# Combining stage: roots that read sums and variances directly, and a layer norm finished on ScalarE and GpSimd

### Which function is being tuned?

```python
def rmsnorm(x, w):
    return x * jax.lax.rsqrt(jnp.mean(x * x, axis=-1, keepdims=True) + EPS) * w
def layernorm(x, w, b):
    m = jnp.mean(x, axis=-1, keepdims=True)
    v = jnp.mean((x - m) ** 2, axis=-1, keepdims=True)
    return (x - m) * jax.lax.rsqrt(v + EPS) * w + b
...
# out[k]: rmsnorm(h_k, rms_wf) of direction k, with h_k = x_k + mixer_k
o = (out[0] + out[1][:, :, ::-1] + out[2][:, ::-1] + out[3][:, ::-1, ::-1]) / 4.0
return layernorm(o, ln_w, ln_b)
```

### Which lines change?

The roots on ScalarE read the sums of squares (scale 1/C, bias eps) and the variance (bias eps) directly, so two small VectorE instructions per tile for them are gone. VectorE's last layer-norm instruction, (centred x reciprocal) + bias, is replaced by a scaling on ScalarE into a new buffer `xs` and an addition on GpSimd. The order of the VectorE steps is rearranged to suit. The names of buffers and semaphores, which also change, are left out here.

```diff
...
                 def column_sums(n, first, last):
-                    pe.wait_ge(s_x2, n + 1)
+                    pe.wait_ge(s_x2, n + 3)
                     nc.tensor.matmul(p_sum[:, 0:C], ones[:, :], x2[:, bass.ds(n, 1), :].rearrange("p t c -> p (t c)"),
                                      start=first, stop=last, skip_group_check=True).then_inc(s_sum, 1)
 
@@ -1490,6 +1491,7 @@
             @block.vector
             def _(dve):
                 nc.vector.memset(ones[:, :], 1.0).then_inc(s_prep, 1)
+                nc.vector.memset(eps[:, :], 1e-5).then_inc(s_prep, 1)
                 dve.wait_ge(s_w, 16 * len(LOADS))
                 nc.vector.tensor_scalar(wf4[:, :], wf_sb[:, :], 1.0 / ORD, None, ALU.mult).then_inc(s_prep, 1)
                 dve.sem_inc(s_acc, 8)
@@ -1517,54 +1519,37 @@
                     dve.sem_inc(s_passed, 1)
                     nc.vector.bn_aggr(mv[:, r, :], stats[:, r, :]).then_inc(s_mv, 1)
 
-                def variance_eps(n, r):
+                def centre(n, r):
                     dve.wait_ge(s_mv, n + 1)
-                    nc.vector.tensor_scalar(ve[:, r:r + 1], mv[:, r, 1:2], 1e-5, None, ALU.add).then_inc(s_ve, 1)
-
-                def centre(n, r):
+                    dve.wait_ge(s_xs, n + 1)
+                    nc.vector.scalar_tensor_tensor(cen[:, r % 2, :], y[:, r, :], mv[:, r, 0:1], lw_sb[:, :], ALU.subtract, ALU.mult
+                                                   ).then_inc(s_cen, 1)
+
+                def deviation(n, r):
                     dve.wait_ge(s_rt2, n + 1)
                     nc.vector.reciprocal(rs2[:, r:r + 1], rt2[:, r:r + 1]).then_inc(s_rs2, 1)
-                    nc.vector.scalar_tensor_tensor(cen[:, r % 2, :], y[:, r, :], mv[:, r, 0:1], lw_sb[:, :], ALU.subtract, ALU.mult
-                                                   ).then_inc(s_cen, 1)
-
-                def layer_norm(n, r):
-                    dve.wait_ge(s_rs2, n + 1)
-                    dve.wait_ge(s_cen, n + 1)
-                    nc.vector.scalar_tensor_tensor(x2[:, bass.ds(n, 1), :].rearrange("p t c -> p (t c)"), cen[:, r % 2, :],
-                                                   rs2[:, r:r + 1], lb_sb[:, :], ALU.mult, ALU.add).then_inc(s_x2, 1)
-
-                def mean_square(n, r):
-                    dve.wait_ge(s_ss, n * 4 + 4)
-                    nc.vector.tensor_scalar(ms[:, r, :], ss[:, r, :], 1.0 / C, 1e-5, ALU.mult, ALU.add).then_inc(s_ms, 1)
-
-                mean_square(0, 0)
 
                 def body(n, r, quarter):
 
                     scale_sum(n, r, 0)
+                    if inside(n, 2, 0):
+                        centre(n + -2, (r - 2) % 4)
+                    scale_sum(n, r, 1)
                     if inside(n, 1, 0):
                         statistics(n + -1, (r - 1) % 4)
-                    scale_sum(n, r, 1)
+                    scale_sum(n, r, 2)
                     if inside(n, 2, 0):
-                        centre(n + -2, (r - 2) % 4)
-                    scale_sum(n, r, 2)
+                        deviation(n + -2, (r - 2) % 4)
+                    scale_sum(n, r, 3)
                     if inside(n, 1, 0):
                         mean_variance(n + -1, (r - 1) % 4)
-                    scale_sum(n, r, 3)
-                    if inside(n, 1, 0):
-                        variance_eps(n + -1, (r - 1) % 4)
-                    if inside(n, 0, 1):
-                        mean_square(n + 1, (r + 1) % 4)
-                    if inside(n, 2, 0):
-                        layer_norm(n + -2, (r - 2) % 4)
 
                 every_tile(body)(dve)
                 statistics(NT - 1, 3)
                 mean_variance(NT - 1, 3)
-                variance_eps(NT - 1, 3)
                 for n in (NT - 2, NT - 1):
                     centre(n, n % 4)
-                    layer_norm(n, n % 4)
+                    deviation(n, n % 4)
                 dve.wait_ge(s_sum, NT)
                 nc.vector.tensor_scalar(mean_sb[:, :], p_sum[:, 0:C], 1.0 / ROWS, None, ALU.mult).then_inc(s_sum, 1)
 
@@ -1578,30 +1563,42 @@
                         nc.scalar.activation(sq[:, o, :], src, ACT.Square, accum_out=ss[:, r, o:o + 1]).then_inc(s_ss, 1)
 
                 def root(n, r):
-                    act.wait_ge(s_ms, n + 1)
-                    nc.scalar.activation(rt[:, r, :], ms[:, r, :], ACT.Sqrt).then_inc(s_rt, 1)
+                    act.wait_ge(s_ss, n * 4 + 4)
+                    nc.scalar.activation(rt[:, r, :], ss[:, r, :], ACT.Sqrt, bias=eps[:, 0:1], scale=1.0 / C).then_inc(s_rt, 1)
 
                 def root2(n, r):
-                    act.wait_ge(s_ve, n + 1)
-                    nc.scalar.activation(rt2[:, r:r + 1], ve[:, r:r + 1], ACT.Sqrt).then_inc(s_rt2, 1)
-
+                    act.wait_ge(s_mv, n + 1)
+                    nc.scalar.activation(rt2[:, r:r + 1], mv[:, r, 1:2], ACT.Sqrt, bias=eps[:, 0:1]).then_inc(s_rt2, 1)
+
+                def scaled(n, r):
+                    act.wait_ge(s_cen, n + 1)
+                    act.wait_ge(s_rs2, n + 1)
+                    act.wait_ge(s_x2, n + 1)
+                    nc.scalar.activation(xs[:, r % 2, :], cen[:, r % 2, :], ACT.Copy, scale=rs2[:, r:r + 1]).then_inc(s_xs, 1)
+
+                act.sem_inc(s_xs, 2)
+                act.wait_ge(s_prep, 3)
                 squares(0, 0)
                 root(0, 0)
 
                 def body(n, r, quarter):
                     if inside(n, 0, 1):
                         squares(n + 1, (r + 1) % 4)
+                        root(n + 1, (r + 1) % 4)
+                    if inside(n, 2, 0):
+                        scaled(n + -2, (r - 2) % 4)
                     if inside(n, 1, 0):
                         root2(n + -1, (r - 1) % 4)
-                    if inside(n, 0, 1):
-                        root(n + 1, (r + 1) % 4)
 
                 every_tile(body)(act)
+                scaled(NT - 2, 2)
                 root2(NT - 1, 3)
+                scaled(NT - 1, 3)
 
             @block.gpsimd
             def _(pool):
-                pool.wait_ge(s_prep, 2)
+                pool.wait_ge(s_prep, 3)
+                pool.sem_inc(s_x2, 2)
 
                 def add_residual(n, r, quarter):
                     pool.wait_ge(s_in[r], quarter * 48 + 48)
@@ -1611,13 +1608,23 @@
                 add_residual(0, 0, 0)
                 add_residual(1, 1, 0)
 
+                def shifted(n, r):
+                    pool.wait_ge(s_xs, n + 3)
+                    pool.sem_inc(s_passed, 1)
+                    nc.gpsimd.tensor_tensor(x2[:, bass.ds(n, 1), :].rearrange("p t c -> p (t c)"), xs[:, r % 2, :],
+                                            lb_sb[:, :], ALU.add).then_inc(s_x2, 1)
+
                 def body(n, r, quarter):
                     pool.wait_ge(s_acc, n * 4 + 12)
                     nc.gpsimd.tensor_tensor(y[:, r, :], acc[:, r, :], wf4[:, :], ALU.mult).then_inc(s_y, 1)
+                    if inside(n, 2, 0):
+                        shifted(n + -2, (r - 2) % 4)
                     if inside(n, 0, 2):
                         add_residual(n + 2, (r + 2) % 4, quarter + (r + 2) // 4)
 
                 every_tile(body)(pool)
+                for n in (NT - 2, NT - 1):
+                    shifted(n, n % 4)
 
         with ExitStack() as ctx:
             m = Pool_(nc, ctx, "wh")
```

More of the change, by code:

```diff
@@ L1398, in combine_and_whiten @@
             h0, acc, y = m.sb("h0", [P, 2, C]), m.sb("acc", [P, 4, C]), m.sb("y", [P, 4, C])
-            sq, ss, ms, rt, rs = (m.sb(k, [P, 4, 4] if k != "sq" else [P, 4, C]) for k in ("sq", "ss", "ms", "rt", "rs"))
+            sq, ss, rt, rs = (m.sb(k, [P, 4, 4] if k != "sq" else [P, 4, C]) for k in ("sq", "ss", "rt", "rs"))
             stats, mv = m.sb("stats", [P, 4, 6]), m.sb("mv", [P, 4, 2])
-            ve, rt2, rs2, cen = m.sb("ve", [P, 4]), m.sb("rt2", [P, 4]), m.sb("rs2", [P, 4]), m.sb("cen", [P, 2, C])
+            rt2, rs2, cen, xs = m.sb("rt2", [P, 4]), m.sb("rs2", [P, 4]), m.sb("cen", [P, 2, C]), m.sb("xs", [P, 2, C])
+            eps = m.sb("eps", [P, 1])
             p_h = m.ps("h", [P, 2, 4, C])
@@ L1405, in combine_and_whiten @@
             s_in = [m.sem(f"loaded{i}") for i in range(4)]
-            s_g, s_h0, s_ss, s_ms, s_rt, s_rs = (m.sem(k) for k in ("h_summed", "h0", "squares", "ms", "root", "recip"))
-            s_acc, s_y, s_bn, s_mv, s_ve = (m.sem(k) for k in ("acc", "y", "stats", "mean_var", "var_eps"))
-            s_rt2, s_rs2, s_cen, s_x2, s_sum = (m.sem(k) for k in ("root2", "recip2", "centred", "x2", "summed"))
+            s_g, s_h0, s_ss, s_rt, s_rs = (m.sem(k) for k in ("h_summed", "h0", "squares", "root", "recip"))
+            s_acc, s_y, s_bn, s_mv = (m.sem(k) for k in ("acc", "y", "stats", "mean_var"))
+            s_rt2, s_rs2, s_cen, s_xs, s_x2, s_sum = (m.sem(k) for k in ("root2", "recip2", "centred", "centred_scaled", "x2", "summed"))
             block = ctx.enter_context(nc.Block())
@@ L1453, in _ @@
                 pe.wait_ge(s_w, 16 * len(LOADS))
```

(2 more changed lines are left out.)

### Where does the old version spend its time?

How to read it: one execution, slowest core, us unless ns; L and a number is a source line. 1 busy time by engine, 2 the same in 40 slices (tenths; PEclk the granted TensorE clock), 3 DMA queues, 4 the chain that set the end, 5 groups by cost and what they waited for, 6 DMA issues and landing times. The chain is left out here.

```text
span 9802.1 us, 147440 instructions
## 1 busy us (share of the span) xinstructions
PE 8629.3 (88%) x39146; PEld 5476.8 (56%) x39250; DVE 7672.2 (78%) x9029; ACT 5792.9 (59%) x10526; POOL 6775.1 (69%) x3316
## 2 busy tenths in 40 slices
PE   8999998978888888888888888888888888888778
PEld 2774676635555555555555555555555555555557
DVE  7005201249999999999999999999999999999976
ACT  1222122356776776777776777767777767777632
POOL 0000000149999899999899999999999999998920
PEclk9999999978888888888888888888988988888899
DMA  0000001433333333333333333333333333333342
GB/s 25 13 13 26 9 17 48 140 91 103 107 104 104 105 102 106 105 104 103 104 103 106 105 104 104 103 103 106 104 104 105 102 105 105 104 103 105 94 144 69
DMA packets 582826, 884.28 MB, mean 90 GB/s; under 512 B 57203, under 2 KB 242519, under 8 KB 580967
## 3 DMA queue, kind: packets, MB, share of 16 engines
q1 hardware_dynamic: 582039, 874.93, 28.8%
HBM read 778.24 MB, written 96.47 MB: 89 GB/s over the span
## 5 line engine op out<-in xcount | busy, mean ns | idle before, releaser
L1351 POOL TENSOR_TENSOR mm_hc<-mm_h,mm_c 128x1024 f32<-128x1024 f32 x2048 | 4810.5, 2361 | 615.4 <-DVE mm_h L1301 545.5
L1301 DVE TENSOR_TENSOR_SCAN mm_h<-mm_da,mm_carry,mm_p_x 128x512 f32<-128x512 f32 x3072 | 3758.9, 1266 | 0.0
L1052 PE MATMUL mm_p_y<-mm_ident,mm_hc 128*128 128x128 f32 x16384 | 2545.6, 306 | 138.7 <-POOL mm_hc L1351 92.9
L1052 PEld LDWEIGHTS mm_p_y<-mm_ident,mm_hc 128*128 128x128 f32 x16384 | 2086.7, 157 | 766.8 <-issue 574.5
L1283 DVE TENSOR_TENSOR mm_p_x<-mm_du,mm_p_b 128x512 f32<-128x512 f32 x3072 | 1951.0, 682 | 131.9 <-POOL mm_du L1335 67.3
L1185 ACT ACTIVATE mm_da<-mm_dt,mm_a 128x512 f32<-128x512 f32 x3072 | 2044.5, 715 | 12.5 <-POOL mm_dt L1332 2.6
L1294 DVE TENSOR_TENSOR_SCAN mm_h<-mm_p_x,mm_carry,mm_bu 128x512 f32<-128x512 f32 x1024 | 1253.7, 1266 | 328.1 <-ACT mm_p_x L1173 273.1
L1033 PE MATMUL mm_p_b<-mm_parts,mm_pick 48*128 48x512 bf16 x1536 | 676.5, 441 | 746.5 <-DVE mm_p_x L1283 746.5
L1342 POOL TENSOR_TENSOR mm_bu<-mm_du,mm_b 128x1024 f32<-128x1024 f32 x512 | 1208.8, 2361 | 0.0
L1033 PEld LDWEIGHTS mm_p_b<-mm_parts,mm_pick 48*128 48x128 bf16 x1536 | 144.9, 94 | 1766.6 <-DVE mm_p_x L1283 1256.6
L1191 ACT ACTIVATE mm_carry<-mm_h,mm_keep_now 128x2 f32<-128x2 f32 x2047 | 591.2, 289 | 872.0 <-DVE mm_h L1301 776.5
(11 more groups left out here) (233 smaller groups left out, 9715.4 us busy)
## 6 DMA issues: line engine op xcount, KB each, us to landing
mm_c<-bc SPq DMA_DIRECT2D x2048, 256.0 KB, 3.2
mm_b<-bc SPq DMA_DIRECT2D x512, 256.0 KB, 3.5
xn<-fc_xn SPq DMA_DIRECT2D x256, 128.0 KB, 2.1
mm_xn<-xn SPq DMA_DIRECT2D x64, 512.0 KB, 4.5
mix<-mm_out SPq DMA_DIRECT2D x128, 256.0 KB, 3.4
co_xo<-mix SPq DMA_DIRECT2D x128, 256.0 KB, 2.8
at_xT<-in_xT SPq DMA_DIRECT2D x4, 2048.0 KB, 10.6
at_xnow<-in_x SPq DMA_DIRECT2D x16, 512.0 KB, 4.5
```

The lines of the kernel that those rows point to most:

```text
L1052: mm = nc.tensor.matmul(y_block(tb, j), hc[:, k % HB, j, tb * P:(tb + 1) * P], ident_sb[:, :], is_transpose=True, start=False, stop=(k % N ...
L1301: nc.vector.tensor_tensor_scan(h[:, k % 4, j, :], da[:, k % 4, j, :], p_x[:, j, :], carry[:, p, k, j:j + 1], ALU.mult, ALU.add).then_inc(s ...
L1351: nc.gpsimd.tensor_tensor(hc[:, k % HB, :, :], h[:, k % 4, :, :], c_sb[:, k % CRING:k % CRING + 1, :].broadcast_to([P, 2, T]), ALU.mult).t ...
```

### What were the times without the change?

| | |
|---|---|
| time, median of 3 (lowest, highest) | 9805.16 us (9802.16, 9806.17) |
| the profiled execution: its own time, its span | 9803.86 us, 9802.1 us |
| combining stage: first scaling (L1505) of the first and of the last of 64 tiles | 9347.2 and 9628.5 us |
| busy in 9360 to 9620 us (260 us): VectorE | 239.05 us |
| same: TensorE matmuls | 192.55 us |
| same: ScalarE | 114.35 us |
| same: GpSimd | 82.58 us |
| granted TensorE clock there | 0.99 |

### Did it help?

Run time stayed within half a per cent, down by 0.15%.

The changed kernel takes 9787.93 us (median; 9785.26 to 9793.46), the kernel before 9803.36 us beside it (9800.34 to 9806.9). The ratio is 0.9985, with an interval of 0.9979 to 0.9991: 15.4 us faster. The profiled execution took 9793.46 us, its span is 9791.6 us.

The account below looks back on a forecast made before the run. The order of waits bounds the combining stage: 3.95 us of new ring plus exclusions, 4.3 us a tile expected, saves 10 us over some 60 tiles, less about 1 us at the end: 9796 us, 8 in 10 between 9778 and 9812.

Parts of the forecast that it names:

- a stage of 4.3 us a tile: Combining stage after the change: 4.3 us expected for each tile, about 0.17 us saved on some 60 tiles, 10 us.
- within 0.2%: Whole kernel: time within 0.2% of before, chance 0.6; faster by more 0.3, slower by more 0.1.
- both steps' 1.6 us: VectorE's mean-square and last layer-norm steps, 0.67 and 1.02 us: VectorE spends 1.6 us between squares' end and next tile's scaling.
- What bounded the stage before: Combining stage, 64 tiles of 4.49 us: only the order of waits sets the pace; VectorE looks full but partly blocks.
- The new ring: Per tile: squares 1.60 us, root 0.2, scaling 0.42, bias add 0.72, residual sum 0.72, which the next tile's squares wait for.
- The size of the exclusion: VectorE's first scaling and centring fall beside GpSimd's bias add and residual sum; each exclusion costs 0.2 to 0.3 us.
- the ring's own work and hand-overs: Squares, root, scaling, bias add and residual sum, with about 0.3 us of hand-overs between engines: 3.95 us a tile.
- two exclusions between VectorE and GpSimd: First scaling and centring against bias add and residual sum: 0.2 to 0.3 us each, so 4.3 us a tile expected.
- the drained end: End of the combining stage: one more hand-over per tile there gives about 1 us back.
- The way to the other side: GpSimd and VectorE each wait twice per tile; GpSimd's run-time address and waits add 0.3 us: 4.9 us a tile, 9828 us.

### Why was the prediction nearly right, and which term was mis-sized?

The prediction was 9796 us (9778 to 9812), by a stage of 4.3 us a tile, with "within 0.2%" as the likeliest outcome; measured were 9787.93 us, 15.4 us or 0.15% faster.

**The main cause.** The kernel is faster because ScalarE's root no longer waits for VectorE's mean square. That step stood blocked beside GpSimd (674 ns at the median, 158 at best), and the last layer-norm step was queued behind it and blocked in its turn, all between the end of the squares and the scaling that depends on them. The prediction counted both steps' 1.6 us on that path; taking off the mean square alone frees both, for the last layer-norm step then started ahead of GpSimd, took 475 ns at the median instead of 1023, and was over before the root was. With the two direct roots alone, and the layer norm left on VectorE, the kernel took 9767.26 us where the kernel before took 9800.78 beside it: 33.5 us. The other half of the change, the layer norm's last step split between ScalarE and GpSimd, gave back about 18 us of that. With the split but the mean square back on VectorE the kernel took 9798.68 us, no faster than before.

**What bounded the stage before: right.** It said that the order of waits sets the pace, not a full VectorE. Two runs show it. The direct roots alone take about 0.8 us a tile off VectorE, whose busy share fell from 92% to 78%, and brought 33.5 us. The split with the mean square kept takes the last layer-norm step (1.02 us) and the variance step off it; the busy share fell to 73%, though the blocked centring put some 0.5 us back, and the kernel gained nothing (9798.68 us).

**The new ring: right.** It said that squares, root, scaling, bias add and residual sum would close a ring that turns once per tile. In the trace after, the squares waited for the residual sum 57 times (97.2 us) and for the flips twice, where before they waited for the flips 56 times. With only the residual sum issued ahead of the bias add, the squares waited for the flips again (59 times), and the kernel took 9781.07 us beside 9800.78.

**The size of the exclusion: the term that was off.** The prediction put 3.95 us for the ring's own work and hand-overs and 0.35 us for two exclusions between VectorE and GpSimd. Its own price, 0.2 to 0.3 us each, makes 0.4 to 0.6: a ring of 4.35 to 4.55 us, between 7 us faster and 5 us slower than before. The ring measured 4.23 us, from 9484.44 to 9488.67. One exclusion alone showed: the residual sum took 0.91 instead of 0.72 us, 0.19 us. VectorE's first scaling (353 ns at the median) cost GpSimd 0.1 us at most. The bias add began 0.27 us after ScalarE's scaling ended, against 0.17 us in the drained end (the last tiles, behind the loop), where its address is fixed; it was 0.18 us there even with the first scaling under way (9617.35 to 9617.70, the bias add from 9617.68). So the 0.1 us seems to go with the run-time address, 46 ns of it GpSimd's register step, and not with the exclusion.

Other terms were off too. The root took 0.30 us instead of 0.2 and ScalarE's scaling 0.49 instead of 0.42; the hand-overs came to 0.2 us instead of 0.3. All this largely cancels, so that 4.3 came within 0.07 us of 4.23 is in part luck. Over 63 steps the stage gained 14.5 us where the prediction had 10 (0.17 us on 60 tiles, counted from the stage's mean of 4.47 us; the 4.49 us that it names is one tile's). The drained end gave back 0.3 us, not 1: from the last first scaling to the column means are 8.0 us before and 8.3 us after. The rest of the 15.4 us, about 1 us, is within the scatter of the executions.

**Where VectorE's blocking counted.** The prediction saw the centring fall beside GpSimd but priced it at 0.2 to 0.3 us. Its record grew from 466 to 993 ns. The 0.2 to 0.3 us was read from the 0.28 us by which VectorE's blocked step had outlasted GpSimd's sum; that is what such a step needs after its release, while its end is put off by the whole growth of its record, about 0.5 us. In the changed kernel the squares waited for GpSimd, so only the residual sum's 0.19 us of it counted. With the residual sum issued first, so that this ring was open, the centring's blocking became part of the bound: moving the centring away as well (476 ns then) took the kernel to 9767.75 us beside 9803.83.

**The way to the other side** that the prediction named, exclusion twice in each direction and a slower address on GpSimd, did not come: GpSimd was held up once a tile, and the address cost 0.1 us at most, where the prediction put 0.3 for it and its waits. (Its 4.9 us a tile would by the same sum, 60 tiles from 4.47 us, be about 9831 us, not 9828.)

What blocked and what did not: the centring, which reads two inputs from SBUF, went from 466 to 993 ns beside GpSimd, and the weighted sum, with one tensor in PSUM, kept its 0.47 us beside the residual sum. The Trainium skill, "SBUF — State Buffer", section "Who interferes with whom", says that a VectorE instruction with two SBUF inputs contends with a GpSimd instruction that reads SBUF, and that one with at most one SBUF input, outside the two-port modes, does not. The traces agree.

### What carries over to other kernels?

Before moving work to a less busy engine, follow each wait once around and ask whether the move closes a ring: on an engine that works in the order of issue a later, unrelated instruction inherits the wait of the one issued ahead of it, as the residual sum did behind the bias add. Try the cheap half of a change alone; here the half that only shortened a dependent chain was worth twice the whole. And an instruction that is far longer at the median than at best may be blocked and not slow. Changing its place can then do what moving work to another engine does not: the centring took 476 instead of 945 ns in its later place, and the stage 3.88 instead of 4.12 us a tile.

### What did the runs show of the hardware?

- An excluded instruction needs less than its free time once it is released: the centring ended 0.28 us after GpSimd's bias add, where its free time is 0.47 us. Its delay is still the whole growth of its record, about 0.5 us.
- Whose record is stretched depends on who starts first, even by little. With GpSimd's bias add 0.01 us ahead (9482.82 and 9482.83), the centring took 0.99 us and the bias add 0.72; in the run with the mean square back on VectorE, in a tile with the centring 0.06 us ahead (9481.39 and 9481.45), the centring took 0.48 us and the bias add 1.01. The last layer-norm step likewise ran free at 0.47 us when it started 0.16 us ahead of GpSimd's product, which then took 0.91 us; started while GpSimd's product still ran, it took 1.02 us.
- A root whose bias is a column of SBUF takes 297 ns where the one without took 205 (medians of 64, same shape), and the variance root 278 where it took 203; so the direct roots were 0.09 and 0.08 us dearer, and the root still came earlier. The scaling of 128x256 by a column takes 492 ns. The Trainium skill, "ScalarE: Activation LUTs", section "What ACT_TABLE_LOAD costs", gives 186 ns and 0.833 ns per element of a row for an ACTIVATE with no operand that is a column, and about 93 ns more for each one that is; worked out from these figures, 492 ns is an estimate for the scaling. The trace agrees, and so does the 92 ns between the two roots.
